# Two fused transformer layers on one core: the last layer's head sums, gates and applies rearranged, and the stages of all engines put in another order

## The chip, the core and the metric

The kernel runs on one core of a Trainium2 chip. That core has five engines with a program each: TensorE (PE, matmuls; its weight loads are listed as PEld), VectorE (DVE), ScalarE (ACT), GpSimd (POOL) and SyncE (SP, which issues DMAs here). The metric is device time in microseconds, the median over runs. TensorE's clock has two levels, 1.2 and 2.4 GHz; PEclk in a row is the share of full speed granted.

## The reference

Four batches of 512 tokens with 256 features. Every layer adds its result to x; each layernorm has no weights.

```python
x = x + xattn0(layernorm(x), ctx, ctx, mask, ...)   # 16 heads of 16, softmax
x = x + ffn0(layernorm(x), w_gate, w_up, w_down)    # 704 wide
x = x + mlstm1(layernorm(x), ctx, ctx, ...)         # 4 heads of 64
x = x + linear1(layernorm(x), weight)
# ffn0: fp4 blocks of 16 on x, h and the weights, h = silu(gate) * up
# mlstm1, per head: ig, fg = [q, k, v] @ kernels + biases
log_D = where(causal, cs - cs.T, -inf) + ig.T       # cs = cumsum(log_sigmoid(fg))
D = exp(log_D - rowmax(log_D))
C = (q @ k.T) / 8 * D
h = (C / (max(abs(rowsum(C)), exp(-rowmax)) + 1e-6)) @ v
out = (h - mean(h)) * rsqrt(var(h) + 1e-5) * outnorm_scale
# linear1: x @ Hadamard, rounded to int4 by the row's largest value, times ternary weights
```

## The kernel before, in words

All sums are in f32 on PE, with tokens or features on 128 partitions. The work is cut into stages; one list ORDER of (stage, index) is made by `plan()` out of seven tables, and each engine's program walks the same list and runs its own part of every stage, so that the tables alone set the order of instructions on each engine. Semaphores join the parts. Matmul results go through three PSUM banks that ACT empties (act_bank), three that DVE empties (dve_bank) and two others (out_bank); a bank is given back by its reader, and banks are taken in the list's order.

FIRST is the prologue. UNIT holds attention, w = 0 to 7 (a batch and half of its heads): `attend` writes score rows (L1379, L1383) that DVE reduces (L962), score columns (L1391, L1392) that ACT exponentiates (L723), and the weighted values (L1399); around it stand `project` (L1365, L1371: keys and queries of a later unit), `split` (DVE, L931 to L933: a value into bf16 parts), `mchain` and `maxima` (row maxima, through SP's DMAs and PE transposes, L1462), `lift`, `leave` (L1470; DVE L1003, L1005: division by the softmax sums), `turn0`, `values` and `out0` (L1349), and the next layernorm: `ln1s` (statistics, DVE L890 to L895; a power on POOL, L529), `ln1a` (apply, DVE L902) and `xt` (transposes, L1330). The blocks of keys that the mask leaves whole are skipped by a branch on flags (DVE L938 to L943, PE L1407, read in L1409). DVE's `wscale` and `wgrid` and PE's `wturn` prepare FFN weights beside attention.

PAIR holds the FFN, p = 0 to 7 (two token tiles): `xscale` and `xgrid` round x to fp4 (DVE L1020 to L1032, POOL L577 to L586), `xturn` turns it (L1528), `gateup` 0 to 3 multiply with 352 columns each (L1539; ACT silu L777, DVE L1120), `hscale` and `hgrid` round h, `hturn` turns it (L1550) and `down` multiplies (L1560, added by DVE L1138). THIRD inserts first stages of the last layer into the pairs: `l1setup` (memsets L1147 to L1149, loads), `ln3s`, `ln3a`, `x3turn`, `gates`, `gaterows` and so on.

BATCH holds the last layer, b = 0 to 3, with the tail of batch b − 1 between: `gates` (L1578: logits of two gates, 4 heads each, in column tiles of 32; ACT L800, L801), `gatelog` (L807 to L809), `gaterows` (DVE scans L1168 to L1174), `gatecols` (L1586), and per head `decay` (L1593; ACT exponential L825), `scores` (L1602: keys zero-padded to 128 rows, ctxz; DVE multiplies by the decay, L1193), `gather` (L1612: values vl stationary, decayed scores moving; ACT copy L837) and `heads` (L1621: transposes back to tokens; DVE copies L1204, L1205). Behind them: `centre`, `norm`, `norm2` (head norm), `ln4s` and `spread` (layernorm; apply L902, transposes), `quant4` (Hadamard by L1349, rounding), `turnq` and `last`. ENDING is the same for batch 3. `last` (L1639, L1285) stores.

Of the kernel before, what the change touches and what calls it, by code (L numbers as in the profile page):

```python
# [38 lines left out]
ALU = mybir.AluOpType  # L39
ACT = mybir.ActivationFunctionType  # L40
AX = mybir.AxisListType
# [61 lines left out]
    ("decay", (3, 1)), ("scores", (3, 0)), ("turnq", 1), ("centre", 2), ("scores", (3, 1)), ("decay", (3, 2)),  # L103
    ("gather", (3, 0)), ("norm", 2), ("last", 1), ("scores", (3, 2)), ("decay", (3, 3)), ("norm2", 2),
    ("gather", (3, 1)), ("heads", (3, 0)), ("scores", (3, 3)), ("ln4s", 2), ("heads", (3, 1)),
    ("gather", (3, 2)), ("heads", (3, 2)), ("gather", (3, 3)), ("spread", 2), ("heads", (3, 3)), ("centre", 3),
    ("quant4", 2), ("turnq", 2), ("norm", 3), ("norm2", 3), ("ln4s", 3), ("spread", 3), ("last", 2),
    ("quant4", 3), ("turnq", 3), ("last", 3),
# [31 lines left out]
    8: (  # L140
        ("heads", (0, 0)),
# [5 lines left out]
def plan():  # L147
# [34 lines left out]
def fused_layers(nc, a, out, kscr, qscr, nscr):  # L182
    ctx = ExitStack()
    with ctx:
# [30 lines left out]
        gbias = sb("gbias", [64, 1])  # L215
# [10 lines left out]
        vpe = sb("vpe", [P, 2, TB])  # L226
        rstd = sb("rstd", [P, 2, TB])
# [59 lines left out]
        ctxz = [[c2([KD, S]) for _ in range(2)] for _ in range(2)]  # L287
        vl = [c2([TB, H1, P]) for _ in range(2)]
# [10 lines left out]
        oT4 = c4([2, S])  # L299
# [19 lines left out]
        dconst = sem("dve_consts")  # L319
        act_full, act_read = sem("act_full"), sem("act_read")  # L320
# [23 lines left out]
        d_exp, d_ready, c_ready, pv1_done = sem("d_exp"), sem("d_ready"), sem("c_ready"), sem("pv1_done")  # L344
        o1_evac, head_read = sem("o1_evac"), sem("head_read")
# [28 lines left out]
        for name, i in ORDER:  # L374
# [14 lines left out]
        def _(sp):  # L389
# [25 lines left out]
            def split(w):  # L415
# [14 lines left out]
                if w == 1:  # L430
# [8 lines left out]
                    load("gb", gbias[0:H1, :], a["gib"].rearrange("(h o) -> h o", o=1))  # L439
                    load("gb", gbias[32:32 + H1, :], a["gfb"].rearrange("(h o) -> h o", o=1))  # L440
# [46 lines left out]
            def last(b):  # L487
                halves = 1 if b + 1 < B else 2
                m = TB // halves
                for i in range(halves):  # L490
# [5 lines left out]
                      "l1setup": l1setup, "heads": heads}  # L496
# [7 lines left out]
        def _(pool):  # L504
# [5 lines left out]
            pool.memset(gbias[:, :], 0.0).then_inc(consts, 1)  # L510
            pool.wait_ge(consts, 6)
# [13 lines left out]
            def power(_i):  # L525
# [3 lines left out]
                pool.tensor_tensor(rstd[:, i % 2, :], vpe[:, i % 2, :], nhalf[:, 0:TB], ALU.pow).then_inc(ln_rstd, 1)  # L529
                n["ln"] += 1  # L530
# [110 lines left out]
            def last(b):  # L641
                if b == B - 1:
# [6 lines left out]
                      "xgrid": xgrid, "hscale": hscale, "hgrid": hgrid, "ln3s": power, "decay": decay,  # L649
# [1057 lines left out]
```

## Time and profile before

| | us |
|---|---|
| runs | 643.04, 647.07, 649.26 (median 647.07) |
| profiled execution | 649.32 |
| its span | 647.4 |

| engine | busy, us | share of span |
|---|---|---|
| PE | 487.2 | 75% |
| DVE | 435.2 | 67% |
| PEld | 305.2 | 47% |
| POOL | 230.4 | 36% |
| ACT | 198.0 | 31% |

Busy time is summed over stages with different limits; weight loads (PEld) run beside matmuls. A row of the timeline has the start, the length of the run of like instructions, the engine, the line, the operation, out<-in with shapes, the count, and in brackets the idle time of that engine just before and what ended it. "issue" is idle time for which nothing in the profile shows a releaser.

### The profile page before, as it was taken

How to read it: one execution, taken by the hardware profiler on the slowest of the kernel's cores; microseconds unless marked ns; L12 is line 12 of the kernel's file. 1: busy time of each engine (PE TensorE's matmuls, PEld its weight loads, DVE VectorE, ACT ScalarE, POOL GpSimd, SP SyncE). 2: the span in 40 equal slices, each digit the busy share in tenths (PEclk: the TensorE clock that was granted, in tenths of full speed). 3: DMA queues.
4: the chain of work that ended last, by engine and by line, in shares of the span. 5: the costliest groups of instructions: out<-in, count | busy, mean ns of one | idle time of the engine just before them, and what ended most of it. 6: DMA issues, size and time to landing. Idle time of an engine off the chain costs nothing.

```text
span 647.4 us, 6984 instructions
## 1 busy us (share of the span) xinstructions
PE 487.2 (75%) x2246; PEld 305.2 (47%) x2262; DVE 435.2 (67%) x854; ACT 198.0 (31%) x371; POOL 230.4 (36%) x153
## 2 busy tenths in 40 slices
PE   4167788768788987969959887768879679579523
PEld 2043446444644635646646554535445455355322
DVE  3744858586567658899898954533276867967854
ACT  2202532325144243222112216222455235233200
POOL 2663323061130103365635552550033414507031
PEclk9777988779999988989979998989799679899857
DMA  8994566116706000000070000000030110000001
GB/s 299 210 241 128 113 148 146 52 55 122 159 19 147 23 5 2 0 1 1 2 130 0 1 1 1 0 1 1 0 66 1 35 31 32 2 0 32 1 1 65
DMA packets 30741, 36.71 MB, mean 57 GB/s; under 512 B 12040, under 2 KB 25800, under 8 KB 29128
## 3 DMA queue, kind: packets, MB, share of 16 engines
q1 hardware_dynamic: 30688, 36.01, 23.6%
q8 instruction: 32, 0.52, 0.4%
q14 instruction: 21, 0.17, 0.1%
HBM read 27.42 MB, written 8.59 MB: 56 GB/s over the span
## 4 chain that ended last, share of the span: by engine, by line
PE 30%; DVE 22%; POOL 9%; issue 5%; ACT 2%; DMA 1%; DVEq 0%; POOLq 0%; ACTq 0%
PE dve_bank L1560 6%; PE dve_bank L1349 4%; PE act_bank L1539 3%; PE dve_bank L1539 3%; DVE arena L902 2%; DVE arena L1193 2%; PE act_bank L1330 2%; PE out_bank L1612 2%; POOL nvar L626 2%; PE dve_bank L1602 2%; DVE arena L1031 2%; POOL arena L586 1%; DVE stat L890 1%; POOL xres L639 1%; PE act_bank L1578 1%
## 5 line engine op out<-in xcount | busy, mean ns | idle before, releaser
L577 POOL TENSOR_TENSOR arena<-arena,small 128x1408 f32<-128x1408 f32 (+2 forms) x19 | 39.9, 2102 | 80.7 <-DVE small L1024 80.6
L676 ACT ACTIVATE arena<-act_bank 128x512 f32<-128x512 f32 (+2 forms) x72 | 34.5, 500 | 111.3 <-PE act_bank L1330 75.0
L962 DVE TENSOR_REDUCE arena<-dve_bank 128x4 f32<-128x512 f32 x64 | 41.9, 688 | 32.9 <-PE dve_bank L1383 32.7
L1602 PE MATMUL dve_bank<-arena 128*128 128x512 f32 (+3 forms) x128 | 44.7, 479 | 18.4 <-DVE arena L1193 16.3
L1330 PE MATMUL act_bank<-ident,arena 128*128 128x128 f32 x128 | 24.8, 357 | 43.1 <-DVE arena L902 36.2
L586 POOL TENSOR_TENSOR arena<-arena,small 128x1408 f32<-128x1408 f32 (+2 forms) x19 | 37.6, 1979 | 49.2 <-DVE arena L1053 29.5
L1560 PE MATMUL dve_bank<-wdT,arena 128*128 128x256 f32 x192 | 52.2, 420 | 2.2 <-ACT arena L676 2.1
L723 ACT ACTIVATE arena<-act_bank 128x512 f32<-128x512 f32 x64 | 35.2, 597 | 54.6 <-PE act_bank L1392 53.4
L1539 PE MATMUL act_bank<-wgT,arena 128*128 128x352 f32 x128 | 44.0, 466 | 1.4 <-ACT arena L676 1.4
L1560 PEld LDWEIGHTS dve_bank<-wdT,arena 128*128 128x128 f32 x192 | 37.0, 206 | 16.1 <-issue 8.3
L1612 PE MATMUL out_bank<-arena 128*128 128x512 f32 (+3 forms) x128 | 43.4, 487 | 0.4 <-DVEq L1197 0.4
L1539 PE MATMUL dve_bank<-wuT,arena 128*128 128x352 f32 x128 | 43.2, 460 | 0.3 <-DVEq L1123 0.3
L529 POOL TENSOR_TENSOR rstd<-vpe,nhalf 128x4 f32<-128x4 f32 x16 | 16.7, 1042 | 74.4 <-DVE vpe L895 74.2
L1602 PEld LDWEIGHTS dve_bank<-arena 128*128 128x128 f32 x128 | 24.2, 206 | 39.4 <-DVE arena L1193 21.5
L1330 PEld LDWEIGHTS act_bank<-ident,arena 128*128 128x128 f32 x128 | 19.8, 184 | 46.0 <-DVE arena L902 28.4
L777 ACT ACTIVATE arena<-act_bank 128x352 f32<-128x352 f32 x32 | 14.8, 463 | 87.1 <-PE act_bank L1539 86.9
L1193 DVE SCALAR_TENSOR_TENSOR arena<-dve_bank,arena 128x512 f32<-128x512 f32 (+1 forms) x64 | 27.4, 485 | 20.9 <-PE dve_bank L1602 14.9
L825 ACT ACTIVATE arena<-act_bank,arena 128x512 f32<-128x512 f32 (+1 forms) x64 | 28.5, 530 | 19.9 <-PE act_bank L1593 18.9
L1612 PEld LDWEIGHTS out_bank<-arena 128*128 128x128 f32 x128 | 25.9, 212 | 17.5 <-issue 11.7
L584 POOL TENSOR_TENSOR arena<-arena 128x1408 f32<-128x1408 f32 x8 | 25.3, 3166 | 23.7 <-DVE arena L1032 23.7
L1379 PE MATMUL dve_bank<-maskb,identb 128*128 128x512 bf16 x64 | 28.5, 445 | 6.1 <-DVEq L969 6.1
L1539 PEld LDWEIGHTS act_bank<-wgT,arena 128*128 128x128 f32 x128 | 23.5, 190 | 16.1 <-issue 2.8
(194 smaller groups left out, 1035.7 us busy)
## 6 DMA issues: line engine op xcount, KB each, us to landing
k_parts<-arena SPq DMA_DIRECT2D x8, 384.0 KB, 2.6
q_parts<-arena SPq DMA_DIRECT2D x8, 384.0 KB, 3.1
arena<-k_parts SPq DMA_DIRECT2D x24, 128.0 KB, 4.0
arena<-k_parts SPq DMA_DIRECT2D x8, 384.0 KB, 5.4
arena<-q_parts SPq DMA_DIRECT2D x8, 384.0 KB, 7.1
xres<-in_x SPq DMA_DIRECT2D x4, 512.0 KB, 10.1
ctxT<-in_ctxT SPq DMA_DIRECT2D x4, 512.0 KB, 10.9
arena<-q_parts SPq DMA_DIRECT2D x8, 256.0 KB, 7.9
```

Of the source, the lines that this page charges most:

```text
L577: pool.tensor_tensor(blocks(xs), blocks(src), bc(recip, nb, BLK), ALU.mult).then_inc(q_scaled, 1)
L586: pool.tensor_tensor(blocks(dst), blocks(xs), bc(scale, nb, BLK), ALU.mult).then_inc(q_out, 1)
L676: act.activation(dst, src, ACT.Copy).then_inc(act_read, 1)
L723: act.activation(pt[:, slot, :], bank()[:, :], ACT.Exp).then_inc(act_read, 1)
L825: ins = act.activation(dec[i % 2][:, kt, 0:S - kt * P], src[:, kt * P:S], ACT.Exp, bias=amt[b % 2][:, kt, h:h + 1], scale=1.0)
L962: dve.tensor_reduce(mx[:, kt, t, 4 * g:4 * g + 4], bank()[:, :].rearrange("p (h k) -> p h k", h=4), AX.X, ALU.max).then_inc(dve_read, 1)
L1193: dve.scalar_tensor_tensor(out=cmat[i % 2][:, kt, 0:m], in0=bank()[:, 0:m], scalar=DH ** -0.5, in1=dec[i % 2][:, kt, 0:m], op0=ALU.mult, o ...
L1330: mm = pe.transpose(dst[:, t * P:(t + 1) * P], src[:, t, k * P:(k + 1) * P], ident[:, :])
L1539: mm = pe.matmul(dst[:, 0:FC], xqT[p % 2][:, k, t * P:(t + 1) * P], wT[:, k, c * FC:(c + 1) * FC], start=(k == 0), stop=(k == KD - 1))
L1560: mm = pe.matmul(dst[:, t * D:(t + 1) * D], hT[0:m, f, t * P:(t + 1) * P], wdT[0:m, f, :], start=(f == 0), stop=(f == NF - 1))
L1602: pe.matmul(dve_bank()[:, 0:S - kt * P], ctxz[b % 2][par][:, u, kt * P:(kt + 1) * P], x3T[b % 2][:, u, kt * P:S], start=True, stop=True).t ...
L1612: mm = pe.matmul(po[i % 2][:, kt * P:S], vl[b % 2][:, kt, h, :], cmat[i % 2][:, kt, 0:S - kt * P], start=(kt == 0), stop=(kt == TB - 1), s ...
```

## The change

In `gather` the decayed scores are now stationary and the values moving, 64 columns of a head and one of ones, so that ten small products come out with tokens on partitions, in an act_bank; the `heads` stage goes, and ACT copies the two pieces (values and sums). `scores` takes 64 rows of ctxT instead of padded copies, which takes away four memsets and two loads per batch. `gates` makes four column tiles (two halves of the tokens by two gates), and ACT adds the bias in four pieces. The applies of `ln3a` and `spread` go from DVE to ACT (scale and shift; DVE makes the negated mean, POOL one multiplication more), also the first step of `quant4`'s rounding and the copy of `gatecols`; the rest of the rounding is the stage `round4`. All seven tables are rewritten.

The new parts, with the tables at the places that are spoken of:

```diff
 UNIT = (
-        ("maxima", "w", 0), ("wturn", "b", -1), ("attend", "w", 0), ("mchain", "w", 1), ("wscale", "b", 0),
-        ("lift", "w", 0), ("ln1s", "b", 2), ("project", "w", 3), ("maxima", "w", 1), ("xbias", "b", 2),
-        ("ln1a", "b", 2), ("leave", "w", 0), ("xt", "b", 2), ("split", "w", 3),
+        ("ln1s", "b", 2), ("attend", "w", 0), ("lift", "w", 0), ("mchain", "w", 1), ("ln1a", "b", 2),
+        ("maxima", "w", 1), ("leave", "w", 0), ("wscale", "b", 0), ("project", "w", 3),
...
-        ("attend", "w", 0), ("mchain", "w", 1), ("split", "w", 3), ("lift", "w", 0), ("project", "w", 3),
-        ("leave", "w", 0), ("wgrid", "b", 0), ("turn0", "b", 0), ("values", "b", 1), ("out0", "b", 0),
+        ("xbias", "b", 2), ("attend", "w", 0), ("lift", "w", 0), ("split", "w", 2), ("mchain", "w", 1),
+        ("xt", "b", 2), ("leave", "w", 0), ("project", "w", 3), ("turn0", "b", 0), ("wgrid", "b", 0),
+        ("maxima", "w", 1), ("values", "b", 1), ("split", "w", 3), ("out0", "b", 0), ("wturn", "b", 0),
...
 PAIR = (
-    ("xgrid", "p", 2), ("hscale", "p", 0), ("gateup1", "p", 1), ("gateup0", "p", 1), ("hturn", "p", -1),
-    ("xscale", "p", 3), ("xturn", "p", 2), ("hgrid", "p", 0), ("down", "p", -1), ("gateup2", "p", 1),
-    ("gateup3", "p", 1),
+    ("gateup3", "p", 0), ("gateup0", "p", 0), ("gateup1", "p", 0), ("xgrid", "p", 2), ("hscale", "p", 0),
+    ("xscale", "p", 3), ("hturn", "p", -1), ("hgrid", "p", 0), ("down", "p", -1), ("xturn", "p", 2),
+    ("gateup2", "p", 1),
...
 THIRD = {
     0: (
-        ("ln2", 3),
-    ),
-    2: (
-        ("l1setup", 0), ("l1setup", 1), ("ln3s", 0),
+        ("ln2", 3), ("l1setup", 0),
     ),
     4: (
-        ("ln3a", 0),
+        ("ln3s", 0),
...
-        ("mtops", 0), ("x3turn", 0), ("gates", 0), ("gatelog", 0), ("gaterows", 0),
+        ("mtops", 0), ("ln3a", 0), ("x3turn", 0), ("l1setup", 1), ("gates", 0), ("gaterows", 0),
+        ("gatelog", 0),
...
-        ("gatecols", 0), ("decay", (0, 0)), ("decay", (0, 1)), ("scores", (0, 0)), ("gather", (0, 0)),
+        ("gatecols", 0), ("decay", (0, 0)), ("decay", (0, 1)), ("scores", (0, 0)),
     ),
     8: (
-        ("heads", (0, 0)),
+        ("gather", (0, 0)),
...
+            def power_shift(_b):
...
+                if i - 2 in applied_late:
+                    done, b = applied_late[i - 2]
+                    pool.wait_ge(done, b + 1)
...
+                pool.tensor_tensor(rstd[:, i % 2, :], vpe[:, i % 2, :], nhalf[:, 0:TB], ALU.pow).then_inc(pstep, 1)
...
+                pool.tensor_tensor(shift[:, i % 2, :], nmean[:, i % 2, :], rstd[:, i % 2, :], ALU.mult).then_inc(ln_rstd, 1)
...
+                act.activation(num[b % 2][:, :, h, :], src[:, :, 0:DH], ACT.Copy)
+                act.activation(small[:, 0, h * TB:(h + 1) * TB], src[:, :, DH], ACT.Copy).then_inc(head_read, 1)
...
+                    ins = act.activation(qi[:, t, :], src[t // 2][:, t % 2, :], ACT.Identity, bias=magic[:, 0:1],
+                                         scale=small[:, 1, 32 + t:33 + t])
...
+                dve.tensor_scalar(nmean[:, i, :], mv[:, i, :, 0], -1.0, None, ALU.mult)
...
-                dve.memset(ctxz[i][0][DH:P, :, :], 0.0).then_inc(dconst, 1)
-                dve.memset(ctxz[i][1][0:DH, :, :], 0.0).then_inc(dconst, 1)
-                dve.memset(vl[i][:, :, :, DH:P], 1.0).then_inc(dconst, 1)
+                dve.memset(vl[i][:, :, :, DH:DH + 1], 1.0).then_inc(dconst, 1)
...
+                dve.wait_ge(head_read, H1 * (b + 1))
...
+                    for half in range(2):
+                        for g in range(2):
+                            at = 64 * half + 32 * g
+                            mm = pe.matmul(dst[at:at + 32, 0:S // 2], gw[:, g, c, :], rhs[:, half * S // 2:(half + 1) * S // 2],
+                                           start=(c == 0), stop=(c == 3), skip_group_check=True)
...
-                    pe.matmul(dve_bank()[:, 0:S - kt * P], ctxz[b % 2][par][:, u, kt * P:(kt + 1) * P],
-                              x3T[b % 2][:, u, kt * P:S], start=True, stop=True).then_inc(dve_full, 1)
+                    pe.matmul(dve_bank()[:, 0:S - kt * P], ctxT[part, u, b * S + kt * P:b * S + (kt + 1) * P],
+                              x3T[b % 2][part, u, kt * P:S], start=True, stop=True).then_inc(dve_full, 1)
...
-                for kt in range(TB):
-                    mm = pe.matmul(po[i % 2][:, kt * P:S], vl[b % 2][:, kt, h, :], cmat[i % 2][:, kt, 0:S - kt * P],
-                                   start=(kt == 0), stop=(kt == TB - 1), skip_group_check=True)
...
+                for t in range(TB):
+                    for kt in range(t + 1):
+                        mm = pe.matmul(dst[:, t, :], cmat[i % 2][:, kt, (t - kt) * P:(t - kt + 1) * P],
+                                       vl[b % 2][:, kt, h, :], start=(kt == 0), stop=(kt == t))
```

How PE's instructions move, first in the prologue. Before (transposes of x, projections, the flags' sum and their read, the values wv, the branch into the first unit):

```order
L1330 MATMUL act_bank<-ident,arena 128x128 x8
L1365 MATMUL act_bank<-ctxT,wk 128x512 x2
L1371 MATMUL act_bank<-arena,wq 128x512 x2
L1365 MATMUL act_bank<-ctxT,wk 128x512 x2
L1371 MATMUL act_bank<-arena,wq 128x512 x2
L1407 MATMUL dve_bank<-flagf,ones 1x4
L1409 TENSOR_LOAD flags
...
L1349 MATMUL dve_bank<-wv,ctxT 128x256 x8
L1433 COMPARE_AND_BRANCH
```

And now:

```order
L1359 MATMUL act_bank<-ident,arena 128x128 x8
L1394 MATMUL act_bank<-ctxT,wk 128x512 x2
L1400 MATMUL act_bank<-arena,wq 128x512 x2
L1378 MATMUL dve_bank<-wv,ctxT 128x256 x8
L1394 MATMUL act_bank<-ctxT,wk 128x512 x2
L1400 MATMUL act_bank<-arena,wq 128x512 x2
L1359 MATMUL act_bank<-ident,arena 128x128 x8
L1436 MATMUL dve_bank<-flagf,ones 1x4
L1438 TENSOR_LOAD flags
...
L1462 COMPARE_AND_BRANCH
```

The values of batch 0 (now L1378) stand ahead of the second projection and of the flags, and the transposes of batch 1 in front of the flags too.

PE between the first two units of attention. Before: unit 0's end, project, maxima (L1462), leave (L1470), xt, the next unit's dead blocks and branch:

```order
L1454 MATMUL out_bank<-maskb,zerob 128x1 x2
L1365 MATMUL act_bank<-ctxT,wk 128x512 x2
L1371 MATMUL act_bank<-arena,wq 128x512 x2
L1462 MATMUL dve_bank<-identb,arena 24x128 x4
L1470 MATMUL dve_bank<-ident,arena 128x128 x8
L1330 MATMUL act_bank<-ident,arena 128x128 x8
L1430 MATMUL out_bank<-maskb,zerob 128x512 x2
L1433 COMPARE_AND_BRANCH
```

And now:

```order
L1483 MATMUL out_bank<-maskb,zerob 128x1 x2
L1491 MATMUL dve_bank<-identb,arena 24x128 x4
L1499 MATMUL dve_bank<-ident,arena 128x128 x8
L1394 MATMUL act_bank<-ctxT,wk 128x512 x2
L1400 MATMUL act_bank<-arena,wq 128x512 x2
L1459 MATMUL out_bank<-maskb,zerob 128x512 x2
L1462 COMPARE_AND_BRANCH
```

Project stands behind maxima and leave; the transposes of xt are gone from this place, and stand behind the next unit.

PE in the last layer, around the gates of batch 1. Before (gates, a heads of one head, a gather, scores, the next heads):

```order
L1578 MATMUL act_bank<-arena,gw 32x512 x4
L1578 MATMUL act_bank<-ctxT,gw 32x512 x4
L1621 MATMUL dve_bank<-ident,arena 128x128 x4
L1612 MATMUL out_bank<-arena 128x512
L1612 MATMUL out_bank<-arena 128x384
L1612 MATMUL out_bank<-arena 128x256
L1612 MATMUL out_bank<-arena 128x128
L1602 MATMUL dve_bank<-arena 128x512
...
L1621 MATMUL dve_bank<-ident,arena 128x128 x4
```

And now (gates, a gather, scores, two gathers, gatecols):

```order
L1609 MATMUL act_bank<-arena,gw 32x256 x8
L1609 MATMUL act_bank<-ctxT,gw 32x256 x8
L1644 MATMUL act_bank<-arena 128x65 x10
L1633 MATMUL dve_bank<-arena,ctxT 128x512
L1633 MATMUL dve_bank<-arena,ctxT 128x384
L1633 MATMUL dve_bank<-arena,ctxT 128x256
L1633 MATMUL dve_bank<-arena,ctxT 128x128
L1644 MATMUL act_bank<-arena 128x65 x20
L1617 MATMUL act_bank<-ident,arena 128x64 x4
```

A gather has ten products of 65 columns, no transposes stand between, and the gates' products have 256 columns.

## Rows read from the trace of the kernel before

**Rows 1.** Busy time by stretch: PE, PEld, DVE, ACT, POOL; then PEclk, DMA share, GB/s.

```profile
58.00:255.00 197.00, 160.93 (x963) 95.97 (x977) 134.20 (x286) 71.58 (x129) 48.45 (x33) 0.89 0.38 84
255.00:450.00 195.00, 164.08 (x629) 107.77 (x629) 137.46 (x213) 50.21 (x114) 91.36 (x46) 0.94 0.06 11
450.00:600.00 150.00, 116.94 (x464) 71.73 (x463) 105.46 (x232) 60.16 (x106) 53.96 (x42) 0.89 0.09 22
```

**Rows 2.** Waits: who waited for whom; us in total, times, longest.

```profile
PE act_bank L1330 <- DVE arena L902: 36.2, 8, 12.7
...
PEld act_bank L1330 <- DVE arena L1005: 7.9, 4, 2.2
```

**Rows 3.** Timeline of the prologue, DVE, then PE.

```profile
21.27 0.69 DVE L931 TENSOR_TENSOR arena<-arena 128x512 f32<-128x512 f32 x1 [3.98 <-ACT arena L695]
...
23.07 1.40 DVE L890 BATCH_NORM_STATS2 stat<-xres 128x6 f32<-128x256 f32 x4
...
27.02 1.62 DVE L938 TENSOR_SCALAR maskb<-arena 128x2048 bf16<-128x2048 int32 x1
...
36.35 1.38 DVE L902 TENSOR_SCALAR arena<-xres,mv,rstd 128x256 f32<-128x256 f32 x4 [2.96 <-issue]
...
33.01 0.19 PE L1407 MATMUL dve_bank<-flagf,ones 128*1 128x4 f32 x2 [13.86 <-DVE flagf L941]
36.38 5.72 PE L1349 MATMUL dve_bank<-wv,ctxT 128*128 128x256 f32 x16 [3.17 <-issue]
```

**Rows 4.** Timeline of PE between an even and an odd unit of attention.

```profile
132.75 1.09 PE L1470 MATMUL dve_bank<-ident,arena 128*128 128x128 f32 x8
136.90 1.97 PE L1330 MATMUL act_bank<-ident,arena 128*128 128x128 f32 x8 [3.05 <-DVE arena L902]
...
142.06 0.61 PE L1379 MATMUL dve_bank<-maskb,identb 128*128 128x512 bf16 x1 [1.02 <-DVEq L969]
```

**Rows 5.** Timeline of the FFN, DVE, then PE.

```profile
320.97 0.91 DVE L1147 MEMSET arena<- 64x1024 f32 x1 [0.38 <-ACTq L681]
...
326.66 0.91 DVE L1149 MEMSET arena<- 128x1024 f32 x1 [0.16 <-issue]
...
365.14 4.48 DVE L902 TENSOR_SCALAR arena<-xres,mv,rstd 128x256 f32<-128x256 f32 x4
...
332.88 1.12 PE L1528 MATMUL act_bank<-ident,arena 128*128 128x128 f32 x4 [6.98 <-POOL arena L586]
333.79 7.75 PE L1560 MATMUL dve_bank<-wdT,arena 128*128 128x256 f32 x24
...
353.40 6.03 PE L1560 MATMUL dve_bank<-wdT,arena 128*128 128x256 f32 x24
```

**Rows 6.** Timeline, prices of single steps; the last from the page's costliest groups.

```profile
68.48 1.97 PE L1399 MATMUL out_bank<-arena 128*32 128x512 f32 x16
...
424.92 0.40 PE L1586 MATMUL dve_bank<-ident,arena 64*128 64x64 f32 x4
...
434.20 4.63 PE L1612 MATMUL out_bank<-arena 128*128 128x512 f32 x8 [0.44 <-DVEq L1197]
...
443.84 0.29 PEld L1560 LDWEIGHTS dve_bank<-wdT,arena 64*128 64x128 f32 x2 [0.33 <-issue]
...
490.65 1.78 ACT L825 ACTIVATE arena<-act_bank,arena 128x512 f32<-128x512 f32 x4
...
492.46 1.91 PE L1578 MATMUL act_bank<-arena,gw 128*32 128x512 f32 x8
...
496.02 0.66 PE L1621 MATMUL dve_bank<-ident,arena 128*128 128x128 f32 x4
496.51 2.32 PE L1612 MATMUL out_bank<-arena 128*128 128x512 f32 x8
...
511.95 3.79 DVE L902 TENSOR_SCALAR arena<-xres,mv,rstd 128x256 f32<-128x256 f32 x4 [0.17 <-POOL rstd L529]
...
L529 POOL TENSOR_TENSOR rstd<-vpe,nhalf 128x4 f32<-128x4 f32 x16 | 16.7, 1042 | 74.4 <-DVE vpe L895 74.2
```

More of the change, by code:

```diff
@@ L104 @@
[L104 to L108, printed above, removed]
+    ("scores", (3, 0)), ("decay", (3, 1)), ("decay", (3, 2)), ("centre", 2), ("round4", 1), ("scores", (3, 1)),
@@ L109 @@
+    ("turnq", 1), ("norm", 2), ("decay", (3, 3)), ("last", 1), ("gather", (3, 0)), ("scores", (3, 2)),
+    ("gather", (3, 1)), ("gather", (3, 2)), ("norm2", 2), ("scores", (3, 3)), ("ln4s", 2), ("gather", (3, 3)),
+    ("spread", 2), ("centre", 3), ("norm", 3), ("quant4", 2), ("norm2", 3), ("round4", 2), ("turnq", 2),
+    ("ln4s", 3), ("last", 2), ("spread", 3), ("quant4", 3), ("round4", 3), ("turnq", 3), ("last", 3),
 )
 FIRST = (
-    ("ln1s", 0), ("ln1a", 0), ("split", 0), ("split", 1), ("xt", 0), ("project", 0), ("ln1s", 1),
@@ L113 @@
-    ("project", 1), ("masksT", 0), ("masks", 0), ("ln1a", 1), ("xbias", 0), ("xbias", 1), ("values", 0),
-    ("krows", 0), ("attend", -1), ("mchain", 0), ("xt", 1), ("maxima", 0), ("project", 2), ("split", 2),
+    ("ln1s", 0), ("ln1a", 0), ("split", 0), ("ln1s", 1), ("xt", 0), ("project", 0), ("masksT", 0),
+    ("values", 0), ("xbias", 0), ("project", 1), ("xt", 1), ("xbias", 1), ("split", 1), ("krows", 0),
+    ("ln1a", 1), ("masks", 0), ("attend", -1), ("project", 2), ("mchain", 0), ("maxima", 0), ("split", 2),
@@ L157, in turn @@
             i, part = at[by] + off, None
-            if stage[-1].isdigit() and stage not in ("turn0", "out0", "norm2", "quant4"):
+            if stage[-1].isdigit() and stage not in ("turn0", "out0", "norm2", "quant4", "round4"):
                 stage, part = stage[:-1], int(stage[-1])
@@ L356, in fused_layers @@
             at += {"xt": 2, "project": 2, "turn0": 2, "xturn": 1, "hturn": 4, "x3turn": 2, "gates": 1,
-                   "decay": 1, "spread": 2, "turnq": 1}.get(name, 0)
+                   "gatecols": 1, "gather": 1, "quant4": 2, "decay": 1, "spread": 2, "turnq": 1}.get(name, 0)
             at += (8 * TB if i >= 0 else 0) if name == "attend" else 0
@@ L365, in fused_layers @@
         for name, i in ORDER:
-            at += {"values": 2, "masks": 1, "maxima": 1, "leave": 2, "out0": 2, "gateup": 1, "down": 1, "gatecols": 1,
-                   "scores": TB, "heads": 1, "quant4": 2, "last": 2}.get(name, 0)
+            at += {"values": 2, "masks": 1, "maxima": 1, "leave": 2, "out0": 2, "gateup": 1, "down": 1,
+                   "scores": TB, "last": 2}.get(name, 0)
             at += (8 * TB if i + 1 < 2 * B else 0) if name == "attend" else 0
@@ L377, in fused_layers @@
                 stats += 1
-            applied += name in ("ln1a", "ln3a", "spread")
+            applied += name == "ln1a"
             scaled_at += (name == "wscale" and i < 3) + (name in ("xscale", "hscale"))
@@ L648, in _ @@
             stages = {"ln1s": power, "xbias": xbias, "krows": krows, "split": split, "ln2": power, "wscale": wscale, "wgrid": wgrid, "xscale": xscale,
[L649 to L650 removed]
+                      "xgrid": xgrid, "hscale": hscale, "hgrid": hgrid, "ln3s": power_shift, "decay": decay,
+                      "norm": norm, "norm2": norm2, "ln4s": power_shift, "mtops": mtops, "last": last}
             for name, i in ORDER:
@@ L853, in _ @@
                       "x3turn": x3turn, "gates": gates, "gatelog": gatelog, "gatecols": gatecols, "decay": decay,
-                      "gather": gather, "centre": centre, "spread": spread, "turnq": turnq}
+                      "gather": gather, "centre": centre, "spread": spread, "turnq": turnq, "ln3a": ln3a,
+                      "quant4": quant4}
             for name, i in ORDER:
@@ L1299, in _ @@
                       "wscale": wscale, "wgrid": wgrid, "ln2": ln2, "xscale": xscale, "xgrid": xgrid, "gateup": gateup, "hscale": hscale,
-                      "hgrid": hgrid, "down": down, "l1setup": l1setup, "ln3s": ln3s, "ln3a": ln3a,
-                      "gaterows": gaterows, "gatecols": gatecols, "scores": scores, "heads": heads, "centre": centre, "norm": norm,
-                      "norm2": norm2, "ln4s": ln4s, "spread": spread, "quant4": quant4, "last": last}
+                      "hgrid": hgrid, "down": down, "l1setup": l1setup, "ln3s": ln3s,
+                      "gaterows": gaterows, "scores": scores, "centre": centre, "norm": norm,
+                      "norm2": norm2, "ln4s": ln4s, "quant4": quant4, "round4": round4, "last": last}
             for name, i in ORDER:
@@ L1650, in _ @@
                       "gates": gates, "turnq": turnq,
-                      "gatecols": gatecols, "decay": decay, "scores": scores, "gather": gather, "heads": heads,
+                      "gatecols": gatecols, "decay": decay, "scores": scores, "gather": gather,
                       "spread": spread, "quant4": quant4, "last": last}
```

169 lines of the change are left out of this document (87 added, 82 removed), and 13 rows, old and new, of the table BATCH.

## The prediction

> **What bounds the kernel now.** I read the table of stretches first, then the waits, then the timeline at the places that the change touches. In the table [rows 1] the reader is to see two things. PE is the busiest engine from 58 to 600 us, but never full: it works 160.93 of 197 us in attention, 164.08 of 195 in the FFN and 116.94 of 150 in layer 1. So some 36, 31 and 33 us of PE gaps can be closed there before PE's own work has to shrink. And ACT is the idle engine: 60.16 of 150 us in layer 1, where DVE has 105.46. The largest single wait of PE in attention and behind it is for the layernorm's apply on DVE, 36.2 us in 8 places [rows 2]; which of them are cheap to remove is read from the timeline.
>
> **The sum**, against the profiled execution (649.3 us, span 647.4), which stands 2.25 us above the median 647.07.
>
> *Prologue.* PE waits 13.86 us for the mask's flags, then 3.17 us for the read and branch, and only then runs values 0, 5.72 us [rows 3]. In the new order values run in that wait: −5.7. On DVE the statistics of batch 1 and the transposed mask, 23.07 to 27.02 (3.95), go ahead of split 1, in front of which DVE idled 3.98 for ScalarE anyway, so they become free; apply 1 (1.38) [rows 3] now precedes the mask instead: flags 3.95 − 1.38 = 2.6 earlier. Given back: the statistics of batch 2, now in front of attend 0's reduces, 1.40 and some 0.8 of aggregation behind it, 2.2. Sum −6. Ends: 0 (PE is early, but some load or the branch is late) and −9.7 (5.7 + 3.95, nothing given back).
>
> *Attention.* In the even unit PE finishes leave at 132.75 + 1.09 = 133.84 and starts the next unit's rows at 142.06 [rows 4]: 8.2 us. Of it 3.05 is the wait for the apply, 1.97 the xt transposes, the rest branch and a wait of 1.02 for DVE's buffers, since split stands ahead of the row maxima there. The change moves project behind leave, where it covers DVE's part of leave, moves xt into the odd unit (its 2 us come back there, half of it under the wait that stands there now), and split behind attend. Of the 8.2 go the 3.05, 1.0 of the transposes and the 1.02 (all that the rows name): that is 5.07. I take −5 for w = 0 and 2, and −1.5 for w = 4, where only the cover remains. In the odd unit the wait for leave's product is 7.9 us in 4 places [rows 2], 2 each; project in front of turn0 covers it, but the maxima copy now stands on DVE behind wgrid, and out0 and the next attend wait for DVE: −1 net, three times. Sum −14.5. Ends: 0, if each wait reappears behind the next buffer, and −22 (all of 5 + 5 + 3 for the even units, the four odd waits closed, 1 more).
>
> *FFN.* Six memsets in a row, 0.91 each from 320.97 on, with their gaps 6.6 us, stand on a DVE that has no slack there [rows 5]. hturn and the x transposes then wait for POOL 6.98 us, and the following down runs at the lower clock level, 7.75 us where others take 6.03 [rows 5]. Two tiny memsets remain. 6.98 does not go whole: the statistics of ln3s 0 only move. −6. The apply of 4.48 us (four instructions that collide with POOL's traffic) goes to ACT, which waits for PE in this stage: −1. gather (0,0), 4.63 us at the lower level [rows 6], leaves its place between the last scores and hturn 7, where hturn 7 and down 7 waited behind it: −4. Four gateups of a pair now run back to back, and xscale stands between hscale and hgrid. DVE does the same work per pair as before; I cost the order at 0, covered by PE's run of gateups; without that cover each pair loses what DVE's chain from hscale to hgrid is longer, and I let it run from −1 to +1 us a pair, −8 to +8. Sum −11.
>
> *Layer 1, per batch.* Gates: 16 passes of 512 columns in two column tiles took from 492.46 to 496.02, 3.56 [rows 6]; the row with four tiles (L1399, 16 passes of 512 columns) took 1.97 [rows 6]: −1.6. Heads: four transposes, 0.66 with the drain, 0.49 to the next matmul [rows 6]; four of them, −2.0. Gather: 8 passes of 512 to 128 columns in 2.32 [rows 6] become 20 passes of 65 columns, each with a new 128-column stationary load. No such row exists. The nearest are f32 transposes with a load each: 0.40/4 = 0.10 for 64 columns, 0.66/4 = 0.165 with drain [rows 6]. I take 0.11: 20 × 0.11 = 2.2, −0.1 each, −0.4. At the lower clock level all double. Scores on 64 rows: where 64-row loads meet 128-row ones the loader stands 0.33 idle [rows 6] instead of 0.11, so 0.2 on entering and on leaving: 8 × 0.2 = +1.6. Bounds 0 and 0.33 each, so 0 to +2.6. PE together −2.4.
>
> On the path, the apply in spread takes DVE 3.79 us when it collides [rows 6], 1.38 when not [rows 3]; on ACT the nearest row is four ACTIVATEs with a pointer operand, 1.78 for 1280 columns [rows 6] where the apply has 1024: −2 in spread; ln3a is hidden. DVE's negation and POOL's extra multiply (POOL's small power takes 1.04 [rows 6]; a cheap one may take a tenth) lengthen the statistics: I take +0.6, ends 0.1 and 1.2. The quantizer's hop DVE to ACT and back: +0.3. The DVE copies of heads go from a DVE that is not last: 0. Gather's evacuation by ACT in two pieces, instead of one plus DVE's: 0 while ACT idles. Two loads fewer per batch go out on SP, a DMA that is 0.09 busy [rows 1]: 0. Two waits are added. DVE's centre now waits for ACT's last piece of gather, with the next scores' products queued behind it; and POOL's shift waits for ACT's apply of two layernorms before, with the decay selects queued behind. Both are released a batch part earlier than they are asked for, by the order: 0, and rival B if ACT is late. Together −3.5 per batch, four times −14. Ends: +2 and −28, which is nearly all of PE's 33 us gap.
>
> **Sum** −6 −14.5 −11 −14 = −45.5: 603.8 profiled, 602 beside the median.
>
> **Rivals.** A, the waits of prologue and attention reappear: the wait for the apply was only the last of several, and the maxima copy behind wgrid, or the branch, ends each gap instead. For: 3.17 us "issue" [rows 3] in front of values belongs to the branch and stays; against: the values' 5.72 needs nothing that the flags give. 602 + 20.5 = 622.5. Chance 0.16.
>
> B, ScalarE becomes the queue of layer 1. It takes 19 more instructions per batch (8 for the two applies, 4 for the quantizer, 4 for gather, 2 for gates, 1 for gatecols), in order behind gatelog's table loads and the decay exponentials, so gather's bank comes free late, and the next scores wait. Decides when its own queue, not PE, ends the waits of gather. Against: 60 busy of 150 us [rows 1]; added are 4 × 19 × 0.45 (1.78/4 [rows 6]) = 34 us, so 94 of 150. Layer 1's −14 vanishes: 616. The Trainium skill, ScalarE: Activation LUTs, "Rules for kernel authors", holds that additions and multiplications belong on VectorE; it speaks against this move, and if it holds here, B is the result. By the same page's "What ACT_TABLE_LOAD costs" the four applies are an estimate of about 2.0 us, not 1.78; the sum would be 1 us higher. The trace before agrees only for a DVE left alone, 1.38, and disagrees where it collides, 3.79. Chance 0.13.
>
> C, slower: gather's stationary loads lie bare. Twenty short passes keep the array half empty, and if the granted clock falls to the 1.2 GHz level while a pass waits for its load, it costs 0.33 (0.165 doubled) instead of 0.11: a gather takes 6.6 us instead of 2.2, 16 gathers +70: 672. From 0.25 us per pass on it outweighs the rest (16 × 20 × 0.14 = 45). Against: transposes with a load each do run at 0.10 to 0.165. For: one gather did run at half speed, 4.63 [rows 6]. Chance 0.07.
>
> D, the waits close fully: −9.7, −22, and 8 more in the FFN: 602 − 19 = 583. Chance 0.12.
>
> The forecast has 0.50; the last 0.02 is a new order that stalls a queue in another way. Its own range is 592 to 612. With A, B and D in, and the unknown FFN order (±8) on top, the range is 572 to 634; outside lie C and the tails. A measurement of this kernel tells 1% (6.5 us) from no change. C and half of the unnamed rest give slower 0.08; same gets 0.04 from the far end of A and B together; faster 0.88.
>
> **What would show it.** Right: values' passes ahead of the flags; the row "apply releases xt" gone from the even units; downs of pairs 3 and 4 as far apart as the others; gather's passes 0.11 apart at a granted clock like the 0.89 of layer 1 now. Wrong: PE waits for a DVE copy of maxima of the same size (A); waits of PE and DVE on ACT's evacuations of gather (B); gather rows above 5 us or a granted clock under 0.8 from 450 us on (C). The forecast fails if PE's idle time in attention stays at 36 us, or the FFN's pairs become longer by more than 1 us each.

## The result, and the profile after

The changed kernel takes 627.11 us (median of 4 runs, 624.95 to 628.4), the kernel before 647.6 beside it: ratio 0.9674, interval 0.9632 to 0.9716. Faster, but by 20 us, not by the 45 that were forecast. The profiled execution is 628.4 us with a span of 626.7.

Both spans cut at the same events of PE (first score rows, first gateup, end of the last down, end of the last gather). Columns as in [rows 1]. Before:

```profile
0.00:43.60 43.60, 15.82 (x46) 9.81 (x47) 21.30 (x44) 7.74 (x12) 21.30 (x26) 0.80 0.91 238
43.60:255.20 211.60, 172.33 (x1022) 102.07 (x1038) 142.44 (x302) 74.12 (x134) 55.64 (x36) 0.88 0.41 94
255.20:447.50 192.30, 161.56 (x619) 106.17 (x619) 135.11 (x207) 48.39 (x109) 91.36 (x46) 0.94 0.06 12
447.50:601.40 153.90, 120.67 (x479) 74.06 (x478) 108.71 (x242) 61.93 (x110) 54.98 (x43) 0.89 0.09 21
601.40:647.40 46.00, 16.86 (x84) 13.07 (x84) 27.65 (x61) 5.85 (x8) 7.17 (x3) 0.67 0.07 23
```

After:

```profile
0.00:37.50 37.50, 16.05 (x54) 10.08 (x54) 21.81 (x46) 8.95 (x14) 21.10 (x27) 0.86 0.83 238
37.50:233.10 195.60, 162.79 (x1013) 95.50 (x1029) 139.40 (x303) 72.51 (x131) 54.36 (x35) 0.91 0.47 109
233.10:416.10 183.00, 157.07 (x627) 103.81 (x628) 127.84 (x205) 51.22 (x115) 92.38 (x48) 0.93 0.03 6
416.10:582.20 166.10, 142.46 (x666) 102.11 (x666) 81.34 (x186) 77.18 (x162) 54.89 (x49) 0.70 0.05 13
582.20:626.70 44.50, 21.94 (x81) 16.01 (x80) 21.07 (x44) 13.87 (x25) 7.37 (x4) 0.62 0.07 24
```

Prologue, attention and FFN gain 6.1, 16.0 and 9.3 us. The fourth row is the surprise: the last layer is 12.2 us longer, with DVE relieved by 27 us, ACT at 77 of 166, and PE busier (142.46 against 120.67) though it was to have less to do. PE's idle time there fell, from 33.23 to 23.64 us, so it is the busy time that grew; 2.45 us of it is gather (0,0), which now stands behind the last down. The granted clock, 0.89 before, is 0.70. The timeline of PE at the first border between two batches of the last layer shows where:

```profile
427.15 2.45 PE L1644 MATMUL act_bank<-arena 128*128 128x65 f32 x20
429.52 2.49 PE L1633 MATMUL dve_bank<-arena,ctxT 64*128 64x512 f32 x8
431.94 4.68 PE L1644 MATMUL act_bank<-arena 128*128 128x65 f32 x40
437.41 0.46 PE L1617 MATMUL act_bank<-ident,arena 64*128 64x64 f32 x4 [0.79 <-DVE arena L1223]
441.23 1.03 PE L1624 MATMUL act_bank<-mparts,selneg 96*128 96x512 bf16 x2 [3.36 <-POOL mparts L585]
442.20 4.63 PE L1633 MATMUL dve_bank<-arena,ctxT 64*128 64x512 f32 x8
446.76 0.61 PE L1624 MATMUL act_bank<-mparts,selneg 96*128 96x512 bf16 x1
447.30 4.63 PE L1633 MATMUL dve_bank<-arena,ctxT 64*128 64x512 f32 x8
451.86 4.53 PE L1644 MATMUL act_bank<-arena 128*128 128x65 f32 x20
456.32 4.63 PE L1633 MATMUL dve_bank<-arena,ctxT 64*128 64x512 f32 x8
...
464.71 1.04 PE L1609 MATMUL act_bank<-ctxT,gw 128*32 128x256 f32 x16
465.68 2.44 PE L1644 MATMUL act_bank<-arena 128*128 128x65 f32 x20
```

and the table of stretches for the piece behind the gap:

```profile
442.00:462.50 20.50, 20.50 (x54) 13.54 (x54) 11.61 (x22) 9.18 (x20) 6.58 (x6) 0.50 0.00 0
```

Before the gap of 3.36 us a gather takes 2.45 and scores 2.49; behind it 4.53 and 4.63. For 20.5 us PE has no idle time at all, and the granted clock is 0.50 throughout; it comes back only within the gates of the next batch. In the kernel before, a wait of 2.12 in this layer was followed by eight transposes and one score stage at the lower level, and from there on by full speed until 508 us:

```profile
454.35 1.97 PE L1330 MATMUL act_bank<-ident,arena 128*128 128x128 f32 x8 [2.12 <-DVE arena L902]
...
456.54 4.21 PE L1602 MATMUL dve_bank<-arena 128*128 128x512 f32 x8
```

So a theory: **scores on 64 rows and gather passes of 65 columns do not bring the clock back after a gap.** It has three forms: one of the two alone is guilty (ROWS, COLUMNS), or each for a part of the stretch (BOTH). The rival is that the loss lies in waits (WAITS).

### The profile page after: what moved, and what is told of

It is laid out like the page before. It is cut to its first block, busy times and chain, and to the rows that moved or that the text cites. A ratio compares the mean times of both kernels' runs of the same rounds, so it can differ in the third digit from the quotient of the medians.

```text
span 626.7 us, 7342 instructions
## 1 busy us (share of the span) xinstructions
PE 500.3 (80%) x2438; PEld 327.5 (52%) x2454; DVE 391.5 (62%) x782; ACT 223.7 (36%) x447; POOL 230.1 (37%) x162
## 4 chain that ended last, share of the span: by engine, by line
PE 45%; DVE 17%; ACT 8%; POOL 6%; issue 4%; DMA 1%; DVEq 0%; ACTq 0%; POOLq 0%
PE dve_bank L1633 6%; PE dve_bank L1589 5%; PE act_bank L1644 5%; PE act_bank L1378 4%; PE act_bank L1568 3%; PE dve_bank L1568 3%; PE dve_bank L1378 3%; PE act_bank L1359 2%; POOL arena L598 2%; POOL arena L600 2%; PE act_bank L1421 2%; DVE arena L1089 2%; ACT arena L833 2%; PE dve_bank L1408 2%; PE dve_bank L1412 2%
## 5 line engine op out<-in xcount | busy, mean ns | idle before, releaser
L1236 DVE SCALAR_TENSOR_TENSOR arena<-dve_bank,arena 128x512 f32<-128x512 f32 (+1 forms) x64 | 29.2, 488 | 62.5 <-PE dve_bank L1633 50.9
L1633 PE MATMUL dve_bank<-arena,ctxT 64*128 64x512 f32 (+3 forms) x128 | 58.3, 612 | 9.4 <-DVE arena L1236 9.4
L1644 PE MATMUL act_bank<-arena 128*128 128x65 f32 x320 | 50.5, 330 | 0.5 <-issue 0.5
L1644 PEld LDWEIGHTS act_bank<-arena 128*128 128x128 f32 x320 | 48.9, 244 | 3.4 <-issue 3.0
L1633 PEld LDWEIGHTS dve_bank<-arena,ctxT 64*128 64x128 f32 x128 | 30.8, 259 | 37.0 <-issue 19.2
L1589 PEld LDWEIGHTS dve_bank<-wdT,arena 128*128 128x128 f32 x192 | 35.2, 196 | 20.3 <-issue 8.3
L1412 PE MATMUL dve_bank<-arena 96*128 96x128 bf16 x256 | 30.9, 252 | 6.1 <-issue 6.1
L1412 PEld LDWEIGHTS dve_bank<-arena 96*128 96x128 bf16 x256 | 24.5, 116 | 19.2 <-issue 12.4
L1568 PEld LDWEIGHTS dve_bank<-wuT,arena 128*128 128x128 f32 x128 | 24.8, 195 | 14.7 <-issue 1.0
L1408 PE MATMUL dve_bank<-maskb,identb 128*128 128x512 bf16 x64 | 30.4, 475 | 2.4 <-DVEq L1026 2.2
```

The costliest lines, as they stand in the source:

```text
L1408: pe.matmul(dst[:, :].rearrange("p (h k) -> p h k", h=4), identb[:, :], maskb[:, t, kt * P:(kt + 1) * P].unsqueeze(1).to_broadcast([P, 4, P]),
L1412: mm = pe.matmul(dst[:, j * P:(j + 1) * P], qs[w % 3][0:RM, 4 * g + j, t * P:(t + 1) * P], ks[w % 3][0:RM, 4 * g + j, kt * P:(kt + 1) * P] ...
L1568: mm = pe.matmul(dst[:, 0:FC], xqT[p % 2][:, k, t * P:(t + 1) * P], wT[:, k, c * FC:(c + 1) * FC], start=(k == 0), stop=(k == KD - 1))
L1589: mm = pe.matmul(dst[:, t * D:(t + 1) * D], hT[0:m, f, t * P:(t + 1) * P], wdT[0:m, f, :], start=(f == 0), stop=(f == NF - 1))
L1633: pe.matmul(dve_bank()[:, 0:S - kt * P], ctxT[part, u, b * S + kt * P:b * S + (kt + 1) * P], x3T[b % 2][part, u, kt * P:S], start=True, st ...
L1644: mm = pe.matmul(dst[:, t, :], cmat[i % 2][:, kt, (t - kt) * P:(t - kt + 1) * P], vl[b % 2][:, kt, h, :], start=(kt == 0), stop=(kt == t))
```

## The experiments

**1 to 3: widen one, the other, both.** Scores on zero-padded keys again:

```diff
-                    pe.matmul(..., ctxT[part, u, b * S + kt * P:b * S + (kt + 1) * P], x3T[b % 2][part, u, kt * P:S], ...)
+                    pe.matmul(..., ctxz[b % 2][par][:, u, kt * P:(kt + 1) * P], x3T[b % 2][:, u, kt * P:S], ...)
...
```

> The changed kernel with one part undone: scores again on 128 rows of zero-padded keys (its memsets and two loads per batch are back). Theory ROWS (64-row score passes do not bring TensorE's clock back after a gap, 128-row ones do): granted clock between the last down and the last gather rises from 0.69 to 0.85 or more, that stretch falls from 168 to about 143 us, time 600 to 606 us. Theory COLUMNS (gather's 65-column passes are what keeps the clock down): clock stays under 0.75, time 620 to 630. BOTH (each alone is enough to keep it down for part of the stretch): clock about 0.78, time 610 to 618. WAITS (the loss is in waits for ScalarE and for the gate rows, and the clock only follows): 625 to 631.

Gather with 128 moving columns (`vl` 128 wide, all beyond the 64 values ones; the added results are not read):

```diff
-        vl = [c2([TB, H1, DH + 1]) for _ in range(2)]
+        vl = [c2([TB, H1, P]) for _ in range(2)]
...
```

> The changed kernel with 128 moving columns in every gather pass (64 values and 64 ones instead of one), scores on 64 rows as changed. Each pass keeps one 128-column weight load, so at equal clock a gather should cost the same 2.4 us. ROWS: clock stays under 0.75, time 624 to 630. COLUMNS: clock 0.85 or more, time 600 to 606. BOTH: about 0.78, 610 to 618. WAITS: 625 to 631.

> Both of these edits together: 128-row scores and 128 moving columns in gather. ROWS and COLUMNS: like the one of the two that recovers, 600 to 606, the other edit adding nothing. BOTH: clock 0.87 or more, 597 to 604, faster than either alone by 5 us or more. WAITS: 625 to 633.

Measured: 605.36 (ratio to before 0.9318, 0.9267 to 0.9369), 610.77 (0.936, 0.9299 to 0.942) and 601.93 (0.9249, 0.9206 to 0.9292). The stretch from the last down to the last gather, in this order:

```profile
413.30:555.70 142.40, 113.00 (x666) 84.31 (x666) 79.76 (x186) 76.89 (x163) 53.82 (x48) 0.83 0.10 23
```
```profile
420.10:568.00 147.90, 123.38 (x666) 88.06 (x666) 80.24 (x186) 76.84 (x163) 53.96 (x48) 0.82 0.06 15
```
```profile
417.00:553.90 136.90, 107.33 (x666) 79.83 (x666) 79.22 (x186) 76.89 (x163) 53.90 (x48) 0.90 0.10 24
```

WAITS falls: with both wide PE's idle time in the stretch is not shorter (29.57 against 23.64), its busy time is (107.33 against 142.46). ROWS falls by the second run and COLUMNS by the first, since each edit alone returns most of what both return (by the ratios 23 and 20 us of 28). BOTH is nearest, but it too expected a smaller gain of the first run (610 to 618) and a larger one of the third (5 us over either alone, where it is 3.4 over the first). Scores and gathers alternate, so the clock comes back behind the first wide stage of either kind: with wide scores in the stage behind the gap; with wide gathers only 15 us later, when two stages of narrow scores and one gather have run at 0.50 (445.30 to 460.40 of the second kernel). Narrow gathers alone do no better: later in the changed kernel forty of their passes run back to back at the lower level.

```profile
563.91 8.79 PE L1644 MATMUL act_bank<-arena 128*128 128x65 f32 x40
```

With both wide the gap of 3.36 us is left behind after one stage. From the timeline of the third kernel:

```profile
441.97 1.04 PE L1630 MATMUL act_bank<-mparts,selneg 96*128 96x512 bf16 x2 [3.36 <-POOL mparts L589]
442.80 3.63 PE L1639 MATMUL dve_bank<-arena 128*128 128x512 f32 x8
...
446.50 2.17 PE L1639 MATMUL dve_bank<-arena 128*128 128x512 f32 x6
...
450.70 2.40 PE L1649 MATMUL act_bank<-arena 128*128 128x128 f32 x20
```

Widening costs nothing at equal clock: 20 passes take 2.40 to 2.50 with 128 columns, 2.45 with 65. And 601.93 is the forecast's 602, in part by luck: by the stages of this run's profile attention gains 19.0 us (14.5 forecast), the FFN 6.0 (11), the last layer with its ending 19.5 (14).

**4: scores on 64 rows alone, in the kernel before** (the edit of experiment 1 the other way round).

> The kernel before with that one part of the change alone: scores on 64 rows of the unpadded keys (memsets and loads left in). ROWS: the granted clock of the last layer falls from 0.89 to under 0.80, time 12 to 25 us longer than before, 660 to 672. COLUMNS and WAITS: 645 to 651. BOTH: 652 to 660, because the gather of before has moving operands of 512 columns and brings the clock back between.

658.73, ratio 1.0138 (1.0083 to 1.0193), within what BOTH expects. The same stretch falls to 0.82:

```profile
446.20:608.90 162.70, 134.04 (x479) 77.23 (x478) 109.38 (x245) 61.73 (x110) 54.12 (x43) 0.82 0.09 20
```

The stretch is 8.8 us longer than before, and PE's busy time in it 13.4 (134.04 against 120.67), without any of the other parts.

**5: the tables of prologue and attention alone, in the kernel before** (FIRST, UNIT and SECOND copied).

> The kernel before with only the three tables of prologue, attention and the passage to the FFN (FIRST, UNIT, SECOND) of the change. PATH theory (the prediction's terms of these stages stand, −6 and −14.5, and the trace of the changed kernel has the first gateup 22 us earlier): 20 to 23 us shorter than before, 626 to 630. RIVAL A (the stages gain only together with the other parts, for instance because a later stage waits anyway): 640 to 650.

621.94, ratio 0.9544 (0.9504 to 0.9585): PATH, and with 28 us even 5 more than it expects at most. Where these 5 us lie is not shown. The rest of the change thus made the kernel longer, not shorter: 0.9544 with these tables alone, 0.9674 with all of it.

**6 and 7: fill the gaps instead.** Dummy matmuls where PE waits in the last layer, in the changed kernel and in the one with both wide forms:

```diff
+            def fill(n):
+                for _ in range(n):
+                    pe.matmul(po[0][:, :], identb[:, :], maskb[:, 0, :], start=True, stop=True)
...
```

> The changed kernel, forms and order untouched, with dummy matmuls (128x128 by 512, bf16, into a bank that nobody reads) where PE waits in the last layer: 22 within the first scores, 14 to 20 behind gatecols of batches 1 to 3, 12 and 6 ahead of the last two spreads, 18 ahead of the last two turnq, 4 ahead of the last two last. They add 158 x 0.22 = 35 us of PE work that lies in gaps. GAPS (the clock falls in PE's gaps; narrow score and gather passes only fail to bring it back, they do not lower it): clock 0.90 or more from the last down to the last gather, 590 to 602. NARROW LOWERS (the narrow passes themselves bring it down): clock under 0.80 there, 612 to 630. DELAY (the fillers overrun the gaps): over 630.

> Both dense forms (scores on 128 rows, gather passes of 128 columns) and the same dummy matmuls. GAPS: 584 to 592, since the hadamard products and transposes behind each gap run at full clock too (about 8 us in the ending, 1 to 3 at each of three batch borders). NARROW LOWERS or DELAY: 600 to 610, nothing gained over both dense forms.

616.37 (0.9469, 0.9402 to 0.9536) and 588.81 (0.906, 0.9004 to 0.9117). (The edit adds 138 dummy matmuls, not 158.) In the narrow kernel (PE timeline):

```profile
436.18 2.97 PE L1596 MATMUL out_bank<-maskb,identb 128*128 128x512 bf16 x13 [0.16 <-issue]
...
439.92 2.20 PE L1640 MATMUL dve_bank<-arena,ctxT 64*128 64x512 f32 x6
443.14 0.48 PE L1640 MATMUL dve_bank<-arena,ctxT 64*128 64x128 f32 x2 [1.02 <-DVE arena L1236]
...
443.88 2.91 PE L1640 MATMUL dve_bank<-arena,ctxT 64*128 64x512 f32 x6
447.57 0.79 PE L1640 MATMUL dve_bank<-arena,ctxT 64*128 64x128 f32 x2 [0.79 <-DVE arena L1236]
448.30 4.53 PE L1651 MATMUL act_bank<-arena 128*128 128x65 f32 x20
452.75 4.63 PE L1640 MATMUL dve_bank<-arena,ctxT 64*128 64x512 f32 x8
```

The filled gap no longer costs the clock: behind it the scores go at full speed. But it falls among the 64-row scores, 2 us behind a wait of 1.02 (the six passes from 443.88 take 2.91, those from 439.92 took 2.20), and it stays down; the wait of 0.79 comes after the fall. By the numbers set beforehand this is NARROW LOWERS (clock 0.77 in the stretch, 616.37), not GAPS. Whether the narrow passes bring the clock down by themselves or only together with a short wait is not shown; ahead of the gap gathers and scores of these forms ran at full speed for 9 us, behind the gates (427.15 to 436.6 of the changed kernel). In the kernel before, 128-row scores ran on at full speed through longer waits:

```profile
481.95 0.49 PE L1602 MATMUL dve_bank<-arena 128*128 128x128 f32 x2 [1.21 <-DVE arena L1193]
...
482.51 2.17 PE L1602 MATMUL dve_bank<-arena 128*128 128x512 f32 x6
486.39 0.49 PE L1602 MATMUL dve_bank<-arena 128*128 128x128 f32 x2 [1.70 <-DVE arena L1193]
```

With both forms wide GAPS holds (588.81). The dummy matmuls are worth about as much in either kernel: by the ratios 13 us in the narrow one and 12 in the wide one, and about as much in the last layer (4.9 and 5.3) and in the ending (4.3 and 4.1). So filling the gaps does not give back what the narrow forms cost.

**8 and 9: the old order of the FFN's pairs**, in the kernel of 3 and in that of 7.

> Both dense forms with the table PAIR of the kernel before (the rest of the order as changed). The prediction costed the new order of the FFN's pairs at nothing, with bounds of 8 us either way: 599 to 605, like both dense forms alone. If the new order is what saved the FFN's 9 us and not the memsets that left: 606 to 612. If it costs: under 598.

> Both dense forms, the dummy matmuls, and the FFN's table PAIR of the kernel before. If the new PAIR order costs 4 us, as the run with the old one hints (ratio 0.9166 against 0.9249, their intervals just meeting): 582 to 587, ratio under 0.903. If that was chance and the order is worth nothing, as predicted: 587 to 592, ratio 0.904 to 0.909.

597.91 (0.9166, 0.9118 to 0.9215) against 0.9249; then 587.07 (0.9014, 0.8981 to 0.9048) against 0.906 (0.9004 to 0.9117). Both lie just on the side that was set for a cost of the new order (under 598; ratio under 0.903), by 5 and 3 us, but each time the intervals overlap. So a cost of some us is likely and not shown, and it is within the bounds of 8 that the prediction gave. There is no gain: what the FFN gained is not from this table. The kernel of 587.07 is the fastest of the study; its last two stretches are

```profile
412.90:544.80 131.90, 112.09 (x718) 80.45 (x723) 78.93 (x186) 76.87 (x163) 53.88 (x48) 0.97 0.11 25
544.80:584.00 39.20, 26.11 (x139) 15.56 (x140) 21.01 (x44) 13.53 (x25) 8.23 (x6) 0.98 0.08 28
```

with a clock of 0.98 in the ending, where it was 0.62.

**10: more fillers**, also within the first scores of a batch.

```diff
-                    if bh == (0, 0) and kt == 3:
-                        fill(22)
+                    if kt == 3:
+                        fill({(0, 0): 26, (1, 0): 5, (1, 1): 7, (2, 0): 14, (3, 0): 10}.get(bh, 0))
```

> The same with dummy matmuls also ahead of the fourth pass of the first scores of batches 1 to 3 (5, 7, 14 and 10 of them), where PE waits 1.2 to 3.3 us for DVE and the clock dips to 0.6 behind. GAPS: 3 to 6 us shorter than without (580 to 584); DELAY (they only push what follows): same or up to 3 us longer.

589.29 (0.9036, 0.9003 to 0.9069): nothing gained over experiment 9, where GAPS expected 3 to 6 us.

**11: the two applies on DVE again**, in the kernel of 3.

```diff
+            def spread(b):
+                ln_apply(ln_at["ln4s", b], xtiles(b), [tmp[:, t, :] for t in range(TB)]).then_inc(ln4_done, 1)
+                dve.wait_ge(ln4_done, b + 1)
...
```

> Both dense forms, with the two applies of the last layer (ln3a and spread) on DVE again. The prediction's term (2 us per batch, because DVE's apply collides with POOL's traffic): 6 to 10 us longer than both dense forms, 608 to 612. RIVAL (the place of the apply is covered either way, or ScalarE's apply takes as long with its queue): within 3 us, 599 to 605.

618.68 (0.9504, 0.9474 to 0.9533), 0.0255 above experiment 3: 16.7 us, twice the term. The FFN and the last layer of this kernel,

```profile
229.00:423.00 194.00, 159.39 (x627) 105.01 (x628) 138.09 (x213) 48.97 (x111) 92.12 (x48) 0.91 0.06 11
423.00:568.50 145.50, 110.34 (x666) 81.75 (x666) 90.93 (x206) 66.70 (x143) 53.86 (x48) 0.86 0.10 22
```

against 186.30 and 136.90: 8.6 us in the last layer and 7.7 in the FFN, where I had put 1. The ending takes 2.5 more (46.00 against 43.50), so the last layer's applies are worth 11.1 where 8 was priced. The 7.7 is uncertain by some us: the FFN of the single profiled executions with the apply on ScalarE and the new order runs from 183.00 (the changed kernel) to 189.50 (experiment 2).

**12: gates in two column tiles**, in the kernel of 3.

```diff
-                            at = 64 * half + 32 * g
-                            mm = pe.matmul(dst[at:at + 32, 0:S // 2], gw[:, g, c, :], rhs[:, half * S // 2:(half + 1) * S // 2], ...)
+                        mm = pe.matmul(dst[32 * g:32 * g + 32, :], gw[:, g, c, :], rhs, ...)
...
```

> Both dense forms, with the gates' products in two column tiles of 512 columns as before. The prediction's term (1.6 us of PE per batch, all on the path): 5 to 7 us longer than both dense forms, 607 to 609. If the gates lie beside other work, or if their full-width passes bring the clock back: 600 to 604.

602.61 (0.9257, 0.9226 to 0.9289), beside 0.9249: the whole term of 6 us is not there. The profiled executions show 2.9 of it in the last layer (139.80 against 136.90), which the spread of the runs can hide.

## Why the prediction was wrong, step by step

**Prologue, −6: −6.1, partly by luck.** The values do run ahead of the flags and leave the path. The 2.6 us of earlier flags do not come: PE gets them at 32.63, before at 33.01 [rows 3].

```profile
15.92 3.62 PE L1378 MATMUL dve_bank<-wv,ctxT 128*128 128x256 f32 x16
...
28.02 1.97 PE L1359 MATMUL act_bank<-ident,arena 128*128 128x128 f32 x8 [5.06 <-DVE arena L959]
32.63 0.19 PE L1436 MATMUL dve_bank<-flagf,ones 128*1 128x4 f32 x2 [2.63 <-DVE flagf L998]
...
37.49 0.61 PE L1408 MATMUL dve_bank<-maskb,identb 128*128 128x512 bf16 x1
```

The 2.2 us of statistics that I gave back fall behind the first rows. Two errors that cancel.

**Attention, −14.5: −16.0.** The gap of [rows 4], 133.84 to 142.06, is now filled by project:

```profile
116.15 1.15 PE L1499 MATMUL dve_bank<-ident,arena 128*128 128x128 f32 x8 [0.36 <-ACT arena L753]
117.14 1.88 PE L1394 MATMUL act_bank<-ctxT,wk 128*128 128x512 f32 x4
118.85 1.88 PE L1400 MATMUL act_bank<-arena,wq 128*128 128x512 f32 x4
...
121.48 0.39 PE L1408 MATMUL dve_bank<-maskb,identb 128*128 128x512 bf16 x1
```

Leave ends at 117.30, rows start at 121.48: 4.2 us, all work but a fraction. Rival A did not come. But the sum priced waits alone, and of the 16.0 only 6.5 are idle time of PE (39.27 to 32.81); the other 9.5 are busy time, which fell with eight transposes that now run in the prologue and with a granted clock of 0.91 instead of 0.88, and the sum had neither. So the size of this term is in part luck. The wait for the apply [rows 2], 36.2 in 8 places, is now

```profile
PE act_bank L1359 <- ACT arena L833: 16.2, 5, 5.2
...
PE act_bank L1359 <- DVE arena L959: 14.7, 2, 9.6
```

where the second line is the prologue alone.

**FFN, −11: −9.3.** The place is right, the split is not: in the new order the apply on ScalarE carries 7.7 us (experiment 11, uncertain as said there) and not 1, and experiment 1, which has four of the memsets back on DVE at their new places, has an FFN of 183.80 against 183.00, so it is probably not their work as such that cost the 6 us. Moving the memsets alone was not tried.

**The last layer, −14: +12.2, and −1.5 in the ending. This is the step that failed.** Not by a wait: rival B is not there, ACT is busy 77 of 166 us, no gather waits for it, and PE's long waits for it are those for the apply. The Trainium skill's rule that spoke for B (ScalarE: Activation LUTs, "Rules for kernel authors") does not hold in this place: experiment 11 has the multiply-and-add on VectorE and is 16.7 us longer. The estimate of about 2.0 us for four applies from the Trainium skill (ScalarE: Activation LUTs, "What ACT_TABLE_LOAD costs") is nearer than my 1.78: they take 0.588 each in the trace, 2.1 together with their overlap. Pass by pass the price was right, 2.45/20 = 0.12 against 0.11. What failed is the sentence "I take 0.11 ... at the lower clock level all double", where I then kept the clock of the kernel before, 0.89; it is 0.70, and the stretch took 12.2 us more. Rival C named the clock, but tied it to bare loads within gather, at 0.33 a pass. Measured is 4.53/20 = 0.23 at the lower level, below the 0.25 from which I let C decide (of its two signs a clock under 0.8 came, gathers above 5 us did not), and it took scores, transposes and Hadamard products down with it. The term 64-row scores was priced as a mode change, +1.6 per batch; at full clock they cost 2.49 against 2.40, 0.1 per head or 1.4 us in all, so the price of that edit was nearly all in the clock (23 us beside narrow gathers, experiment 1; 9.6 without them, experiment 4). With both forms wide, the last layer is 17.0 us shorter than before and the ending 2.5 (43.50 of a span of 597.4): the −14 was there, with at most a part of the gates' share (experiment 12) and with more than the apply's (11.1 for 8).

**Range and chances.** 627.11 is inside the range of 572 to 634, but outside the forecast's own 592 to 612. That the range holds it is luck: A and B, which had widened it upwards (622.5 and 616), did not come, and C's mechanism in a weaker form, for which I had no case, took the 25 us.

## What to carry to other kernels

Two forms of a product that cost the same at full clock need not leave the clock the same behind the next gap: price a new form at both levels of the clock, together with the stages that it alternates with, since one wide stage of two returned most of the clock here and padding was free. Where PE must wait, dummy products in the gap were worth 12 to 13 us here, beside the wide forms and not in their place.

## What the runs showed of the hardware that was not expected

PE can be busy without a break for 20.5 us at 0.50 granted, while it runs only scores of 64 rows and gather passes of 65 columns (and single decay products and eight transposes). The granted clock rose while gates in four column tiles, Hadamard products or 128-row scores ran, and behind a gather with 128 columns. A gather of twenty passes takes the same 2.4 to 2.5 us with 65 or 128 moving columns.
